# A graph kernel whose two message rounds hold eight halves of gathered rows instead of four

**Profiler page.** The page is one execution under the profiler, slowest core; times in us unless marked ns, Lnnn a source line. Parts: engine busy times, 40 slices in busy tenths (PEclk is TensorE's granted clock), DMA queues, the critical chain, the costliest instruction groups (busy, mean ns, idle before and its releaser), DMA issues.

```text
span 7939.7 us, 70541 instructions
## 1 busy us (share of the span) xinstructions
PE 4369.0 (55%) x19983; PEld 3429.4 (43%) x19983; DVE 3368.9 (42%) x7053; ACT 1298.4 (16%) x3301; POOL 4742.2 (60%) x4809
## 2 busy tenths in 40 slices
PE   6333333333336333333333336777787777777788
PEld 3333333333334333333333334555555566666686
DVE  6322323222326544444445554323323344444478
ACT  2000000000002000000000003444444333333303
POOL 3666666666663777777777664666666544444413
PEclk8555555555557555555556667776777788888899
DMA  6111111111115111111112222222222444444476
GB/s 240 46 46 46 46 47 46 46 46 47 46 46 184 46 46 46 46 46 46 46 46 63 76 78 85 91 91 91 92 91 92 125 144 141 141 141 141 141 262 218
DMA packets 406898, 714.46 MB, mean 90 GB/s; under 512 B 103871, under 2 KB 180706, under 8 KB 405796
## 3 DMA queue, kind: packets, MB, share of 16 engines
q1 hardware_dynamic: 255622, 387.89, 15.8%
q0 software_dynamic: 150912, 322.24, 14.5%
HBM read 509.82 MB, written 199.90 MB: 89 GB/s over the span
## 4 chain that ended last, share of the span: by engine, by line
issue 33%; another core or an unknown queue 31%; PE 17%; DVE 12%; ACT 3%; POOL 3%; DVEq 1%; DMA 1%; SPq 0%; ACTq 0%; POOLq 0%
PE banks L1507 6%; PE banks L1561 4%; PE banks L1385 2%; PE banks L1496 2%; DVE work L1191 2%; DVE first_place L837 1%; PE banks L1558 1%; DVE work L1140 1%; DVE x_onehot L820 1%; ACT buf_a L652 1%; DVE onehot L820 1%; DVE buf_a L939 1%; ACT work L636 1%; POOL buf_x L520 1%
## 5 line engine op out<-in xcount | busy, mean ns | idle before, releaser
L520 POOL DMA_INDIRECT edge_rows<-messages,idx_stage x1568 | 1547.6, 987 | 904.7 <-issue 466.4
L1411 PE MATMUL banks<-onehot,edge_rows 128*128 128x128 f32 x3136 | 798.9, 415 | 1279.0 <-DMA edge_rows<-messages,idx_stage 758.5
L1411 PEld LDWEIGHTS banks<-onehot,edge_rows 128*128 128x128 f32 x3136 | 682.5, 308 | 1405.5 <-DMA edge_rows<-messages,idx_stage 829.5
L563 POOL DMA_INDIRECT sorted_rows<-edge_rows,idx_stage x784 | 772.2, 985 | 627.8 <-DVE edge_rows L1229 410.7
L563 POOL DMA_INDIRECT sorted_rows<-buf_a,idx_stage x784 | 769.1, 981 | 621.2 <-DVE buf_a L1229 379.5
L520 POOL DMA_INDIRECT buf_a<-messages,idx_stage x784 | 797.0, 1017 | 348.5 <-issue 231.5
L520 POOL DMA_INDIRECT buf_x<-messages,idx_stage x784 | 749.3, 956 | 380.4 <-issue 243.4
L1411 PE MATMUL banks<-x_onehot,buf_x 128*128 128x128 f32 x1568 | 417.0, 421 | 697.9 <-DMA buf_x<-messages,idx_stage 363.0
L939 DVE TENSOR_TENSOR buf_a<-buf_a,banks 128x128 f32 x392 | 112.5, 287 | 1584.7 <-remote 1438.5
L1507 PE MATMUL banks<-work,buf_a 128*128 128x128 f32 x4744 | 697.7, 310 | 17.4 <-DVE work L1191 13.9
L1507 PEld LDWEIGHTS banks<-work,buf_a 128*128 128x128 f32 x4744 | 667.4, 224 | 86.6 <-issue 72.9
(11 more groups left out here) (164 smaller groups left out, 5244.2 us busy)
## 6 DMA issues: line engine op xcount, KB each, us to landing
buf_a<-sorted_rows SPq DMA_DIRECT2D x593, 288.0 KB
messages<-work SPq DMA_DIRECT2D x196, 320.0 KB, 2.2
buf_a<-dst_rows SPq DMA_DIRECT2D x198, 256.0 KB
buf_a<-in_attr SPq DMA_DIRECT2D x198, 128.0 KB
buf_a<-h_in SPq DMA_DIRECT2D x396, 64.0 KB
edge_rows<-messages,idx_stage POOLq DMA_INDIRECT x1568
buf_x<-messages,idx_stage POOLq DMA_INDIRECT x784
buf_a<-messages,idx_stage POOLq DMA_INDIRECT x784
```

What stands on the lines that cost most here:

```text
L520: nc.gpsimd.indirect_dma_start(gathered[p][h][:, t, :], None, source, bass.IndirectOffsetOnAxis(ap=idx_stage[:, h, t:t + 1], axis=0),).the ...
L563: nc.gpsimd.indirect_dma_start(sorted_rows, bass.IndirectOffsetOnAxis(ap=idx_stage[:, 2 * u + h, t:t + 1], axis=0), msg_halves[2 * u + h][ ...
L1411: last = nc.tensor.matmul(ps_sums[slot][j], rows_in_slot[:, j * GROUP_TILES + t, :], hot[:, j * GROUP_TILES + t, :], start=(t == 0), stop= ...
```

**Timings so far.**

| what | value |
|---|---|
| time, median of 3 (range) | 7943.63 us (7942.03 to 7947.09) |
| the profiled execution, its span | 7941.53 us, 7939.7 us |
| GpSimd busy | 4742.2 us (60%) |
| TensorE busy, VectorE busy | 4369.0 us (55%), 3368.9 us (42%) |
| all gathers (L520), busy | 3094 us (1547.6 + 797.0 + 749.3) for 3,136 |
| idle time of GpSimd before gathers, ended by VectorE's `idx_stage` (L815) | 595.2 us, 101 times |
| idle time of TensorE before L1411 from `edge_rows`, ended by a gather | 758.5 us |
| mean busy share of the DMA engines, 300 to 2200 us | 18%, 46 GB/s |

**Computes.**

```python
def _round(x, w, b, gamma, beta, src, dst, etype):       # run twice
    h = relu(_bn(x, gamma, beta))
    h = einsum('nd,od->no', h, w) + b                    # N x (5*128)
    h3 = h.reshape(N, T, D)
    msg = h3[src, etype]                                 # one 128-wide row per edge
    return segment_sum(msg, dst, num_segments=N)

x = layernorm(x + round2(round1(x)) + x)
# then: h = x @ W_in; W = ssp(ssp-filter(edge_attr)) ; out = segment_sum(h[src] * W, dst)
# x = layernorm(x + ssp(out @ Wo1 + bo1) @ Wo2 + bo2)
```

**Modification.** The number of slots for gathered rows and of staged index lists goes from four to eight. GpSimd and TensorE walk over eight slots, the index list of half k + 8 is staged when half k has been added, and the loops are grouped by four iterations instead of two. The banks of block sums stay four, and so do the one-hot buffers. The six further slots lie in `buf_x` in the first round and in `buf_a` in the second, where `h_rows` moves by 512 columns.

```diff
--- before.py
+++ after.py
@@ -39,7 +39,8 @@
 ITERS = -(-E // (ITER_TILES * P))
 HALVES = 2 * ITERS + 2
 TILES = ITERS * ITER_TILES
-GATHER_SLOTS = 4
+GATHER_SLOTS = 8
+SLOT_ITERS = GATHER_SLOTS // 2
 PAIRS = ITERS // 2
 MSG_SLOTS = 4
 MSG_COLS = 16 * 512
@@ -85,7 +86,7 @@
 
 EXP_LN_SET = 6
 CONSTANTS = 17
-assert ITERS % 2 == 0 and FIRST_ITERS % 2 == 0 and CHUNK_ITERS % 2 == 0
+assert ITERS % 2 == 0 and FIRST_ITERS % SLOT_ITERS == 0 and CHUNK_ITERS % 2 == 0
 assert X_COLS * X_PARTS == N and X_COLS % BN_CHUNK == 0 and GROUPS % 4 == 0
 assert FIRST_STEPS >= STEPS_IN[0] and FIRST_STEPS <= WIDE and HOT <= WIDE and 4 * LOOP4Y == OUT_SLOTS * LOOP8Y == CHUNKS - 1
 
@@ -178,10 +179,11 @@
         ln_log, ln_rstd = (ln_cols[:, OUT_SLOTS * (32 + 4 * i):OUT_SLOTS * (36 + 4 * i)] for i in range(2))
 
         half_cols = HALF_TILES * D
-        gathered = [[c.rearrange("p (t n) -> p t n", t=HALF_TILES) for c in (
-            edge_rows[:, 0:half_cols], edge_rows[:, half_cols:2 * half_cols],
-            spare[:, at:at + half_cols], spare[:, at + half_cols:at + 2 * half_cols])]
-            for spare, at in ((buf_x, 0), (buf_a, 3 * WIDE))]
+        own_halves = [edge_rows[:, i * half_cols:(i + 1) * half_cols] for i in range(2)]
+        spare_halves = [[buf_x[:, i * half_cols:(i + 1) * half_cols] for i in range(GATHER_SLOTS - 2)],
+                        [buf_a[:, at:at + half_cols] for at in
+                         [3 * WIDE + i * half_cols for i in range(2)] + [8 * WIDE + i * half_cols for i in range(4)]]]
+        gathered = [[c.rearrange("p (t n) -> p t n", t=HALF_TILES) for c in own_halves + spare] for spare in spare_halves]
         msg_halves = [c[:, h * HALF_TILES * ROW:(h + 1) * HALF_TILES * ROW].rearrange("p (t n) -> p t n", t=HALF_TILES)
                       for c in (edge_rows, buf_a[:, MSG_COLS:MSG_COLS + 2 * HALF_TILES * ROW]) for h in range(2)]
         out_rows = work[:, 0:SLOTS * TD].rearrange("p (q n) -> p q n", q=SLOTS)
@@ -197,7 +199,7 @@
         rows_in = buf_a[:, 2 * WIDE:2 * WIDE + STEP_SLOTS * GROUP_TILES * ROW].rearrange("p (q t n) -> p q t n", q=STEP_SLOTS, t=GROUP_TILES)
         x_in, squares, centred = (work[:, i * WIDE:(i + 1) * WIDE] for i in range(3))
         square_sum, sd, rstd = (buf_a[:, 10432 + 8 * i:10436 + 8 * i] for i in range(3))
-        h_rows = buf_a[:, 8 * WIDE:9 * WIDE]
+        h_rows = buf_a[:, 7 * WIDE:8 * WIDE]
         y_rows = [c[:, i * WIDE:(i + 1) * WIDE] for c in (edge_rows, onehot[:, :, :, :].rearrange("p h t n -> p (h t n)"))
                   for i in range(4)]
 
@@ -511,16 +513,15 @@
             def gather_pass(p, source, last_wait):
                 for s, v in last_wait:
                     pool.wait_ge(s, v)
-                for r in turns(pool, 0, ITERS // 2):
-                    for h in range(GATHER_SLOTS):
-
-
-                        pool.wait_ge(s_idx[p], r * GATHER_SLOTS + (h + 1))
-                        for t in range(HALF_TILES):
-                            nc.gpsimd.indirect_dma_start(
-                                gathered[p][h][:, t, :], None, source,
-                                bass.IndirectOffsetOnAxis(ap=idx_stage[:, h, t:t + 1], axis=0),
-                            ).then_inc(s_gather[h][t // GROUP_TILES], 16)
+                for half in turns(pool, 0, 2 * ITERS):
+                    slot = half % GATHER_SLOTS
+
+                    pool.wait_ge(s_idx[p], half + 1)
+                    for t in range(HALF_TILES):
+                        nc.gpsimd.indirect_dma_start(
+                            gathered[p][slot][:, t, :], None, source,
+                            bass.IndirectOffsetOnAxis(ap=idx_stage[:, slot, t:t + 1], axis=0),
+                        ).then_inc(s_gather[slot][t // GROUP_TILES], 16)
 
 
             pool.wait_ge(s_setup, RANGE_LINKS)
@@ -1006,10 +1007,11 @@
 
             def round_half(p, acc, r, u, h, i, bases, beyond):
                 k = r * 2 + h
+                bank = (2 * u + h) % 4
                 if beyond:
                     build_onehot(p, k + 1, 1 - h)
                 else:
-                    build_onehot(p, k + AHEAD, (2 * u + h + AHEAD) % 4)
+                    build_onehot(p, k + AHEAD, (bank + AHEAD) % 4)
                 if p == 0:
                     count_lanes(k, h, 0, i)
                     build_high(p, r + h, 1 - h)
@@ -1021,7 +1023,7 @@
                     pass_lanes(k, h)
                     add_places(k, h)
                 for j in range(2):
-                    accumulate(p, acc, r, h, j, bases, 2 * u + h)
+                    accumulate(p, acc, r, h, j, bases, bank)
                 if beyond:
                     beyond_window(p, acc, r, h)
                 if p == 1:
@@ -1029,12 +1031,16 @@
                 stage_indices(p, k + GATHER_SLOTS, 2 * u + h)
 
             def round_loop(p, acc, first, end, i, beyond):
-                for r2 in turns(dve, first // 2, end // 2, beyond):
-                    for u in range(2):
-                        r = r2 * 2 + u
-                        bases = load_bases(r)
-                        for h in range(2):
-                            round_half(p, acc, r, u, h, i, bases, beyond)
+                def round_iteration(r, u):
+                    bases = load_bases(r)
+                    for h in range(2):
+                        round_half(p, acc, r, u, h, i, bases, beyond)
+
+                for r4 in turns(dve, first // SLOT_ITERS, end // SLOT_ITERS, beyond):
+                    for u in range(SLOT_ITERS):
+                        round_iteration(r4 * SLOT_ITERS + u, u)
+                for r in range(end // SLOT_ITERS * SLOT_ITERS, end):
+                    round_iteration(r, r % SLOT_ITERS)
 
             def hots_ahead(p):
                 for half in range(1, AHEAD):
@@ -1051,14 +1057,12 @@
                 hots_ahead(0)
                 round_loop(0, buf_a, 0, FIRST_ITERS, 0, False)
                 round_loop(0, buf_a, FIRST_ITERS, CHUNK_ITERS, 1, False)
-                for r2 in turns(dve, CHUNK_ITERS // 2, PAIRS):
-                    for u in range(2):
-                        r = r2 * 2 + u
-                        bases = load_bases(r)
-                        dve.wait_ge(s_acc[0], r * 4 + SUMS)
-                        node_stats(1, buf_a, r - CHUNK_ITERS)
-                        for h in range(2):
-                            round_half(0, buf_a, r, u, h, 1, bases, False)
+                for r in turns(dve, CHUNK_ITERS, ITERS):
+                    bases = load_bases(r)
+                    dve.wait_ge(s_acc[0], r * 4 + SUMS)
+                    node_stats(1, buf_a, r - CHUNK_ITERS)
+                    for h in range(2):
+                        round_half(0, buf_a, r, r % SLOT_ITERS, h, 1, bases, False)
 
             def rank_beyond():
                 round_loop(1, buf_x, 0, FIRST_ITERS, 0, True)
@@ -1088,11 +1092,8 @@
                 round_loop(1, buf_x, 0, FIRST_ITERS, 0, False)
                 load_lanes(1)
                 round_loop(1, buf_x, FIRST_ITERS, CHUNK_ITERS, 1, False)
-                for u in range(2):
-                    chunk_step(CHUNK_ITERS + u, u, u == 0)
-                for r2 in turns(dve, CHUNK_ITERS // 2 + 1, PAIRS):
-                    for u in range(2):
-                        chunk_step(r2 * 2 + u, u, False)
+                for r in turns(dve, CHUNK_ITERS, ITERS):
+                    chunk_step(r, r % SLOT_ITERS, r == CHUNK_ITERS)
 
             def round_pass(p):
                 dve.wait_ge(s_clear[p], 1)
@@ -1393,22 +1394,24 @@
                 for n in range(TRANS_ITERS * SLOTS, BLOCKS):
                     transform_block(n, n)
 
-            def aggregate(p, r2, u, h, beyond, between=None):
-                r = r2 * 2 + u
+            def aggregate(p, r4, u, h, beyond, between=None):
+                r = r4 * SLOT_ITERS + u
                 slot = 2 * u + h
+                bank = slot % 4
+                earlier_uses = p * len(range(slot, 2 * ITERS, GATHER_SLOTS))
                 rows_in_slot = gathered[p][slot]
-                hot = hots[h if beyond else slot]
+                hot = hots[h if beyond else bank]
                 for j in range(2):
                     if j and between:
                         between()
                     g = r * 4 + (2 * h + j)
-                    pe.wait_ge(s_gather[2 * u + h][j], r2 * (16 * GROUP_TILES) + 16 * GROUP_TILES * (1 + p * PAIRS))
+                    pe.wait_ge(s_gather[slot][j], r4 * (16 * GROUP_TILES) + 16 * GROUP_TILES * (1 + earlier_uses))
                     pe.wait_ge(s_onehot[p], r * 2 + (h + 1))
 
                     if j == 0:
                         pe.wait_ge(s_acc[p], g + 2)
                     for t in range(GROUP_TILES):
-                        last = nc.tensor.matmul(ps_sums[slot][j], rows_in_slot[:, j * GROUP_TILES + t, :], hot[:, j * GROUP_TILES + t, :],
+                        last = nc.tensor.matmul(ps_sums[bank][j], rows_in_slot[:, j * GROUP_TILES + t, :], hot[:, j * GROUP_TILES + t, :],
```

(18 more changed lines are left out.)

**Outcome.** Change in run time: +0.45%.

| | before | after |
|---|---|---|
| median of 8 runs each, us | 7944.69 | 7980.72 |
| range, us | 7940.03 to 7953.91 | 7972.76 to 7991.35 |
| ratio after / before, 95% interval | | 1.0045 [1.0034, 1.0056] |

The kernel became slower by 36 us, 0.45%. The forecast was 7544 us.

What follows compares the result with a forecast made beforehand. GpSimd's gathers were taken to set the pace in both rounds: 3094 us busy plus 941 us gaps, 4035 of about 4518 us. At most 483 us could go, a sixth of it lost: 7944 - 400 = 7544 us, range 7450 to 7870.

Steps and rivals of the forecast that it cites:

- What the change removes is GpSimd's stops: Both rounds: gathers need 4035 us of about 4518, so removing GpSimd's waits for index lists saves at most 483 us.
- TensorE and VectorE catch up: Both rounds, four banks kept: TensorE needs 3 to 4 us for a half with rows there, VectorE 4.4 in the first.
- Late instructions: First round: TensorE issued one matmul, then nothing for 2.43 us without a visible wait, as if its instructions came late.
- slow stretches: First round, around a GpSimd stop: TensorE issued one matmul, then nothing for 2.43 us, with no wait in the trace.
- The other side, 7980 us: Both rounds: instructions arrive only when gathers pause, stalls lengthen, backlog some 20 us per round; about 7980 us; slower 0.08.

**Why the prediction was wrong.**

**Main cause.** The stops of GpSimd were not caused by too few slots. In these rounds the kernel gets through one gather in about 1.43 us in the long run, whatever the number of slots, though GpSimd can start one in 1.26 us. The same 1256 gathers ran in the 1800 us from 400 to 2200 us with four slots and with eight. With half of the gathers left out, and as many halves, matmuls and additions, the kernel took 5779.71 us instead of 7894.58, a ratio of 0.732; 1.35 us went with each gather. GpSimd runs ahead until the slots are full and then stops for what is missing, after four halves or after eight. In the first round that was 268.6 us before and 262.4 us after. What falls behind meanwhile is not the rows: in both kernels the last packet of every gather between 400 and 2200 us ended 2.1 to 3.2 us after the gather's start. It is TensorE's work on them and the counter that tells VectorE of it, and these catch up only around GpSimd's stops.

**"What the change removes is GpSimd's stops", at most 483 us.** This is the step that failed. The prediction read the stops as the effect of a passing stall of TensorE or VectorE that a longer queue of work would bridge. A longer queue bridges a stall only if the other engines can catch up while the gathers go on. Here they do not, on average, so the stops come back with the number of gathers, however deep the queue: 400 of the 483 us were expected to go (7944 - 400 = 7544), and from the first gather to the last 7 us went in the first round and 11 us in the second. The clearest sign: with 64 instead of 128 rows in each gather GpSimd's step fell from 1.26 to 1.21 us, and eight gathers still took 11.46 us; its stops from 400 to 2200 us grew from 216.5 to 273.2 us.

**"TensorE and VectorE catch up".** They do, in 2 to 5 us for a half, but only around GpSimd's stops. In the last 10 us before the stop at 1193 us TensorE's recorded matmuls came up to 2.8 us apart, and in the 25 us before that, where its records do keep up with the gathers, a half recorded as ended at 1166.65 us raised its counter 31 us later. The prediction took VectorE's 35.64 us of idle time behind that stop for late instructions. VectorE was waiting for TensorE's counter. The Trainium skill, "Perfetto Trace Analysis", section "Tensor Engine Instruction (MATMUL, LD_WEIGHTS)", says that the profiler estimates a matmul's end and does not observe it. The 31 us fit that, but they would also fit a matmul that ended in time and a counter that rose late.

**Late instructions** (the prediction's reading of the slow stretches, and of its way to the other side). Wrong. With the written-out loops of both engines turned into hardware loops, and four slots, one of the two instruction queues brought nothing between 900 and 1400 us, the other three packets instead of seven, and the slow stretches, a VectorE idle time of 37.57 us and the time (7965.92 us beside 7953.62) stayed.

**The other side, 7980 us.** The prediction named a way to a slower kernel: both engines resume only when the gathers pause, so nothing is gained, and each round ends with a longer backlog, some 20 us. The measured time was 7980.72 us, and but for the late instructions this is what the traces show: 20.0 us up to the second round's first gather and 17.7 us more up to the end of the second round's matmuls. With hardware loops in both engines, so that only the slots differ, eight cost 34 us more than four. This way got a chance of 0.08 because of one VectorE idle time that ended while gathers ran. That idle time said nothing about the average over eight halves, which was the question. The even spacing of the stops spoke against slack and should have weighed more: up to 1199.31 and 1234.85 us GpSimd stood for 6.10 and 5.60 us, 11.7 us in every 91.7, eight halves each time.

**TensorE's part is small.** With two of four matmuls of each sum left out the kernel took 7856.38 us, beside 7916.94 with all of them over fewer columns: 60.6 us, 0.15 us for a half of 11.46. The columns hardly count: with 37% fewer the ratio to the kernel before is 1.0024, with all of them 1.0045. Nor does the clock explain the pace: in the first round the mean granted clock, as a share of the 2.4 GHz level, was 0.58 after and 0.53 before, so TensorE had more of the upper level, at the same pace.

**What a gather is charged for.** Not bytes: rows of 256 instead of 512 bytes left 7914.58 us, ratio 1.0026, with the DMA engines' share down from 0.18 to 0.10. Not rows: 64 instead of 128 left 7998.65 us, ratio 1.0046. What is left is the gather as such, its start or its completion, or its packets: the trace counts 32 for a gather in all these kernels (11,264 for 353 gathers from 900 to 1400 us before, 11,200 for 350 with half the rows), so packets and gathers were never told apart. The Trainium skill, "DMA: Bandwidth & Descriptors", section "Why a DMA increments its semaphore by 16 and not by 1", says that all 16 engines post their increment for a DMA from GpSimd, whatever its shape; so by that page the runs with half the rows or half the bytes posted as many as before, which fits their unchanged pace. It is no proof, and no run here counts those increments: gathers with fewer completions, or fewer gathers of more rows, were not tried.

**What stays open.** Why gathers that land in time hold back TensorE's matmuls or the counters it raises, and what sets the 1.43 us for a gather, these runs do not show.

**What to carry to other kernels.**

Before adding buffers, divide the length of a steady stretch by the work done in it. If a producer stops with an even period, and stop and run together come to a fixed time for a piece of work, suspect that its stops are the limit and not slack; then more buffers only make them rarer and longer, and the backlog at the end of the phase grows by the extra depth (36 us here). A cheap test is to leave out half of the producer's work, with all else kept. In this kernel a gather costs about 1.4 us, with 128 or 64 rows of 512 bytes and with 128 rows of 256 bytes, so what is left to try is fewer gathers, not deeper slots.

**What the runs showed of the hardware that was not expected.**

- Halving the rows of a gather shortened its busy time on GpSimd only from 955 to 905 ns, and left the pace of eight in 11.46 us; halving its bytes left 952 ns.
- While gathers ran back to back, every gather's last packet ended within 3.2 us of its start, but TensorE's recorded matmuls slowed, in the last stretch before a stop to one in 2.8 us (0.37 busy, 2.43 idle with no releaser), in written-out and in looped code alike; they ran freely some 4 us after the gathers paused.
- A counter that TensorE raises can come 31 us after the recorded end of the matmul that raises it.
